# Score products of the second attention block as 32-row tiles, two heads and two banks at a time

**Trace summary.** How to read it: one execution, slowest core, us unless ns; L and a number is a source line. 1 busy time by engine, 2 the same in 40 slices (tenths; PEclk the granted TensorE clock), 3 DMA queues, 4 the chain that set the end, 5 groups by cost and what they waited for, 6 DMA issues and landing times.

```text
span 346.2 us, 8225 instructions; the slowest of 8 cores (338.3 to 346.2 us)
## 1 busy us (share of the span) xinstructions
PE 321.9 (93%) x2624; PEld 240.2 (69%) x2624; DVE 228.6 (66%) x611; ACT 240.0 (69%) x1099; POOL 136.1 (39%) x307
## 2 busy tenths in 40 slices
PE   0389999999999999999999969999999999999995
PEld 0156766777677777777777647878877777877674
DVE  1755657988889888888888644422366666666673
ACT  1018748998899988899988934321687777777771
POOL 6651212744556566555634477113211330222000
PEclk9999999999999999999999989999999999999997
DMA  6970000000000000000000000000000000000000
GB/s 149 291 265 1 3 1 2 3 6 2 2 2 2 3 1 3 1 2 2 4 0 2 3 1 0 2 0 2 1 1 2 11 12 0 12 11 1 9 11 22
DMA packets 3370, 7.34 MB, mean 21 GB/s; under 512 B 416, under 2 KB 2592, under 8 KB 3072
## 3 DMA queue, kind: packets, MB, share of 16 engines
q1 hardware_dynamic: 3328, 6.81, 6.8%
HBM read 6.16 MB, written 0.66 MB: 20 GB/s over the span
## 4 chain that ended last, share of the span: by engine, by line
PE 91%; DVE 3%; DMA 2%; ACT 2%; issue 1%; SPq 0%; DVEq 0%; ACTq 0%
PE bank L637 14%; PE bank L624 11%; PE bank L657 8%; PE bank L607 7%; PE bank L1352 5%; PE bank L1349 5%; PE bank L1365 4%; PE bank L590 3%; PE bank L938 3%; PE bank L1402 3%; DMA X<-in_x 2%; PE bank L620 2%; PE bank L1324 2%; PE bank L923 2%; PE bank L1435 2%; PE bank L1422 1%
## 5 line engine op out<-in xcount | busy, mean ns | idle before, releaser
L416 ACT ACTIVATE p_a<-bank,negmax_a 128x128 f32<-128x128 f32 (+1 forms) x320 | 112.2, 393 | 10.1 <-DVE negmax_a L489 10.0
L416 ACT ACTIVATION_READ_ACCUMULATOR p_a<-bank,negmax_a 128x1 f32 x320 | 75.6, 236 | 0.0
L489 DVE TENSOR_REDUCE negmax_a<-bank 128x4 f32<-128x512 f32 (+1 forms) x80 | 53.2, 666 | 6.2 <-PE bank L624 3.4
L637 PE MATMUL bank<-ident,p_a 128*128 128x128 f32 (+1 forms) x320 | 54.3, 295 | 0.3 <-ACT pT_a L425 0.3
L1137 ACT ACTIVATE p_l<-bank,negmax_l 128x116 f32<-128x116 f32 (+1 forms) x128 | 44.5, 354 | 7.7 <-DVE negmax_l L1203 6.6
L1203 DVE TENSOR_REDUCE negmax_l<-bank 96x2 f32<-96x256 f32 (+1 forms) x64 | 26.3, 410 | 28.4 <-PE bank L1349 15.4
L624 PE MATMUL bank<-kT_a,qT_a 32*128 32x128 f32 (+1 forms) x256 | 44.5, 300 | 0.0
L624 PEld LDWEIGHTS bank<-kT_a,qT_a 32*128 32x128 f32 x256 | 35.4, 201 | 12.4 <-issue 12.2
L637 PEld LDWEIGHTS bank<-ident,p_a 128*128 128x128 f32 (+1 forms) x320 | 35.0, 144 | 12.9 <-issue 10.1
L657 PE MATMUL bank<-pT_a,vpad_a 128*32 128x128 f32 (+1 forms) x640 | 34.8, 291 | 0.0
L425 ACT ACTIVATE pT_a<-bank 128x512 f32<-128x512 f32 (+1 forms) x48 | 30.2, 630 | 6.1 <-PE bank L637 6.1
(11 more groups left out here) (179 smaller groups left out, 717.7 us busy)
## 6 DMA issues: line engine op xcount, KB each, us to landing
ff_pack_sb<-in_ff_pack SPq DMA_DIRECT2D x1, 1685.0 KB, 15.1
last_pack_sb<-in_last_pack SPq DMA_DIRECT2D x1, 1360.0 KB, 18.2
self_pack_sb<-in_self_pack SPq DMA_DIRECT2D x1, 640.0 KB, 9.4
VEC<-in_vectors SPq DMA_DIRECT2D x1, 640.0 KB, 11.9
out<-yt_l SPq DMA_DIRECT2D x8, 80.0 KB, 1.6
X<-in_x SPq DMA_DIRECT2D x1, 480.0 KB, 8.2
cross_pack_sb<-in_cross_pack SPq DMA_DIRECT2D x1, 480.0 KB, 10.9
ctxT<-in_ctxT SPq DMA_DIRECT2D x1, 360.0 KB, 10.3
```

The source lines that it names most:

```text
L416: last = act.activation(p[:, u, c, 128 * k:128 * k + nk], score_bank(j, c)[:, 128 * k:128 * k + nk], ACT.Exp, bias=negmax[:, 4 * c + k:4 * ...
L489: dve.tensor_reduce(negmax[:, 4 * c:4 * c + 4], src, AX.X, ALU.max, negate=True).then_inc(s_reduced, 1)
L637: last = pe.transpose(PT[(u + c) % 2][0:nk, 128 * k:128 * k + N], p[:, u, c, 128 * k:128 * k + nk], M.ident[:, :])
```

**Old kernel.**

| | kernel before |
|---|---|
| time, median of three runs | 343.43 us |
| profiled execution, slowest core | span 346.2 us |
| the other cores of it | 338.3 to 340.2 us |
| PE busy | 321.9 us (93%) |
| DVE busy | 228.6 us (66%) |
| ACT busy | 240.0 us (69%) |
| POOL busy | 136.1 us (39%) |

**Computes.**

```python
query = hidden_states @ Wq                    # 128 x 160
keyt  = enc @ Wk                              # 116 x 160
valt  = enc @ Wv
hs = _mha(query, keyt, valt)                  # 8 heads, softmax over 116 keys
ca_q1 = jnp.einsum('btc,th->bch', ca, Wq_ca)  # 96 x 160
ca_q1 = ca_q1[:, indices, :]                  # 96 rows spread to 128
ca_hs1 = _mha(ca_q1, residual, residual)      # 8 heads, softmax over 128 keys
ca_q2 = ca_hs1 @ Wq
ca_k2 = ca @ Wk_ca
ca_v2 = ca @ Wv_ca
ca_hs2 = _mha(ca_q2, ca_k2, ca_v2)
out = (hs + ca_hs2) @ Wout + b_out + residual
```

**Change tried.** The four masked copies of `caq` and of the keys go, and with them GpSimd's step. Each score product takes only the 32 rows of its head. One call of `scores` now makes two chunks, one for each bank, in alternation, and waits until both banks have been read. The calls of TensorE's order are merged in pairs; the orders of the other engines keep their places.

```diff
-    caq = sb("caq", [128, B, 4, C])
+    caq = sb("caq", [128, B, C])
-    keys, kB = sb("keys", [128, S2 * NE]), sb("kB", [128, 2, 4, S2 * NE])
+    keys = sb("keys", [128, 2, S2 * NE])
...
         for r in range(4):
-            sp.dma_start(caq[32 * r + DL:32 * r + DL + CA, :, r, :], d["ca"]).then_inc(caq_loaded, 16)
+            sp.dma_start(caq[32 * r + DL:32 * r + DL + CA, :, :], d["ca"]).then_inc(caq_loaded, 16)
...
-        def place_blocks(j):
-
-            pool.wait_ge(qk_ready, j + 1)
-            if j >= 2:
-                pool.wait_ge(s_done, NCH * (j - 1))
-            shape = [128, 4, S2 * NE]
-            pool.tensor_tensor(kB[:, j % 2, :, :], keys[:, :].unsqueeze(1).broadcast_to(shape),
-                               M.quad[:, :].unsqueeze(2).broadcast_to(shape), ALU.mult).then_inc(blocks_ready, 1)
...
-            at(place_blocks, i + 2)
...
-            if j >= 1:
-                act.wait_ge(blocks_ready, j)
             act.activation(qk[:, j % 2, :], PRJ[:, 0:S2 * T2], ACT.Copy, scale=scale)
-            act.activation(keys[:, :], PRJ[:, S2 * T2:S2 * T2 + S2 * NE], ACT.Copy).then_inc(qk_ready, 1)
+            act.activation(keys[:, j % 2, :], PRJ[:, S2 * T2:S2 * T2 + S2 * NE], ACT.Copy).then_inc(qk_ready, 1)
...
-        def scores(j, c):
-            n = NCH * j + c
+        def scores(j, pair):
+
+            n = NCH * j + 2 * pair
             if n == 0:
                 pe.wait_ge(caq_loaded, 64)
             if n >= 2:
-                pe.wait_ge(p_ready, n - 1)
-            if c == 0:
+                pe.wait_ge(p_ready, n)
+            if pair == 0:
                 pe.wait_ge(qk_ready, j + 1)
-            if c == 4:
-                pe.wait_ge(blocks_ready, j + 1)
-            bank, r, u = S[c % 2], c % 4, j % 2
-            if c < 4:
-                last = pe.matmul(bank[0:C, 0:256], caq[:, j, r, :], qk[:, u, :], start=True, stop=True)
+            u = j % 2
+            if pair < 2:
+                for e in range(2):
+                    r = 32 * (2 * pair + e)
+                    pe.matmul(S[e][0:C, 0:256], caq[r:r + 32, j, :], qk[r:r + 32, u, :], start=True, stop=True,
+                              tile_position=(r, 0)).then_inc(s_done, 1)
             else:
                 for s in range(S2):
-                    last = pe.matmul(bank[:, 128 * s:128 * s + NE], qk[:, u, T2 * s:T2 * s + N],
-                                     kB[:, u, r, NE * s:NE * s + NE], start=True, stop=True)
-            last.then_inc(s_done, 1)
+                    for e in range(2):
+                        r = 32 * (2 * (pair - 2) + e)
+                        last = pe.matmul(S[e][:, 128 * s:128 * s + NE], qk[r:r + 32, u, T2 * s:T2 * s + N],
+                                         keys[r:r + 32, u, NE * s:NE * s + NE], start=True, stop=True,
+                                         tile_position=(r, 0))
+                        if s == 1:
+                            last.then_inc(s_done, 1)
...
                 scores(0, 0)
-                scores(0, 1)
                 between(pe)
             at(turn_p, i, 0)
             at(weighted, i - 1, 3)
             at(turn_p, i, 1)
-            at(scores, i, 6)
             at(turn_p2, i - 1)
-            at(scores, i, 7)
+            at(scores, i, 3)
             at(turn_p, i, 2)
             at(weighted2, i - 1)
             at(weighted, i, 0)
+            at(turn_rec1, i)
             if i != -1:
                 at(scores, i + 1, 0)
-            at(turn_rec1, i)
-            if i != -1:
-                at(scores, i + 1, 1)
             at(project_qk, i + 2)
-            at(scores, i + 1, 2)
             at(weighted, i, 1)
-            at(scores, i + 1, 3)
+            at(scores, i + 1, 1)
             at(project_out, i - 1)
             at(turn, i + 3)
             at(turn_rec, i)
...
             at(turn_p, i, 3)
             if i != -2:
                 at(project_v, i + 2)
-            at(scores, i + 1, 4)
-            at(scores, i + 1, 5)
+            at(scores, i + 1, 2)
             at(weighted, i, 2)
```

**Effect.** New time over old: 1.146, so slower.

The changed kernel took 396.02 us (median of four runs, 392.95 to 401.57), beside 345.42 us for the kernel before. The ratio is 1.146, with a 95% interval from 1.129 to 1.162: slower by 15%. The forecast was 335 us.

The account below looks back on a forecast made before the run. TensorE was taken to bound the second block at 12.17 us per item. Tiles take off 1.9, part comes back, net 1.2 us; over seven periods 8.4, and 343.4 less 8.4 gives 335 us, range 328 to 341.

Parts of the forecast that it names:

- GpSimd's step: Making the masked keys goes, but GpSimd is busy only 2.79 of 12 us and off the path.
- two tiles in different rows run side by side: Second block's score products: two heads in different array rows may overlap, taking off 40%, 1.9 us per item.
- 4.9 us of busy time: Time per item that the two score lines are busy, from 39.3 us in all; the 40% was taken off this.
- part of it would come back: A pair of heads waits until both banks are read, leaving about 1.2 us per item of the 1.9 saved.
- coupled banks: Four rounds of 2.55 us take 10.2 us per item; TensorE's surplus work between two pairs adds to it.
- net at full clock: Second block: about 10.9 to 11 us per item, 1.2 us less than the 12.17 before.
- seven periods: The saving of 1.2 us per item counted over seven periods, 8.4 us in all.
- way to the other side: Row tiles do not overlap, matmuls cost the same, coupled banks add about 0.5 us per item: 347 us.

Follow-up runs that it names:

- full-depth fillers: Changed kernel plus one useless 128-row matmul, 256 columns, ahead of each group of transposes of p; 429.49 us, beside 347.06 for the kernel before.

**Why the prediction was wrong.**

**The main cause is TensorE's clock, and the forecast had no term for it.** Every time in the sum came from rows at a granted clock of 1.00, and the forecast took it, without saying so, that the changed kernel would keep that clock. It did not: in the second block the granted clock fell to 0.50 (1.2 of 2.4 GHz) for most of the time, and an item took 20.06 us there, against 12.17 before and 11.56 in the stretches where the changed kernel still had 1.00. With the 128-row products put back and the pairs of the change kept, the second block ran at 1.00, but for 3.4 to 6.8 us at its start on three of eight cores, and the kernel took 353.57 us, beside 348.53 for the kernel before. With the 32-row products alone, in the old order and with the old waits, it took 416.59 us. So nearly all of the loss comes from the 32-row tiles, and about 5 us from the pairs and the new order.

**What the engine did when the clock fell.** The first fall, at 244 to 250 us, comes where the first block ends and TensorE pauses for the exponentials, for up to 1.2 us at a time. The pairs lengthen these pauses (before, the one that was recorded is 0.26 us), and the kernel with full-depth pairs has them too, up to 1.1 us; there three of eight cores fell, and they came back within 6.8 us. With the 32-row products alone the pause was 0.53 us, and all eight cores fell. After that the engine was not idle by the profile: TensorE counts as busy for 20.00 of 20 us at 0.50, and for 19.85 of 20 at 1.00 in the kernel with full-depth pairs. One core of the changed kernel fell again at 290.7 and 318.0 us, with no pause over 0.16 us before it. The Trainium skill (TensorE: Matmul & The Clock Gate, Part 1) says that the clock has these two levels and that a monitor of how busy TensorE has been chooses between them. The two levels agree with the 0.50 and 1.00 of the traces; the busy time of the profile did not tell which one came. What told was whether the matmuls use 32 or 128 rows of the array. One useless matmul of 32 rows ahead of each group of transposes left all eight cores at mean clocks of 0.772 to 0.786 in the profiled execution; the same matmul over 128 rows brought seven of the eight to 0.902 or more, and 26 of 32 cores over four executions to 0.874 or more. Six of the 32 stayed near 0.80, for a reason that was not found, and so that kernel took 429.49 us. At least three quarters of the multiplications in the 128-row score products of the kernel before are by zero, and with them the clock held at 1.00. The 32-row products here are all tiles, so depth and addressing by tiles are not told apart.

**That two tiles in different rows run side by side was right, and the term for it too large.** The forecast took 1.9 us per item off for it. At full clock the four pairs of an item take about 2.5 us up to the next start (0.61, 0.60, 0.64 and 0.63), and 3.8 us as 128-row products in the same order, so the saving is about 1.4 us. The forecast had started from 4.9 us of busy time, which counts the drawn-out ends of matmuls as well. The Trainium skill (TensorE: Matmul & The Clock Gate, Part 3) says that tiles in different row groups run concurrently, which the 0.64 us for a pair against 0.97 us agrees with.

**That part of it would come back was right; where it came back was not.** The forecast had 0.7 us per item for the coupled banks. The pairs with full-depth products took 12.44 us per item against 12.17, so waiting for both banks costs 0.27 us. From there the tiles bring it to 11.56, which is 0.88 and not 1.4 us. The other 0.5 us is lost in the products next to the tiles: the one behind a pair of the `ca` branch takes 0.41 us up to the next start against 0.32 behind a full-depth pair, and the one ahead of a main pair 0.53 against 0.44. The weight load behind the `ca` pair no longer starts ahead of its matmul: 277.59 and 277.60 us, where the full-depth pair is followed by a load at 281.73 and a matmul at 281.94. About 0.1 of the 0.5 us shows up as a longer wait for the exponentials; what the rest is was not tried. Together that is 0.8 us per item given back.

**A cost outside the items had no term either.** Where the first block ends and the second one goes on alone, the pairs cost 2.4 us once (8.46 us between two score products against 6.02): TensorE pauses there for 0.95 and 1.10 us, against 0.26 before.

**The net at full clock was forecast at 1.2 us per item and measured at 0.61.** Over seven periods that is 4.3 us instead of 8.4. Had the clock held, an estimate from these rows is 345.4 less 4.3 and plus 2.4, or between 343 and 344 us: hardly a gain, above the range of 328 to 341 that was given, and nothing like the loss that came.

**The way to the other side was the wrong one.** The forecast named tiles that do not overlap, at 347 us. They do overlap; and nothing in it led to 396.

**GpSimd's step** was said to be off the path. The runs bear that out as far as they go: in the kernel that keeps the masked keys and takes the pairs, no wait of another engine between 281 and 293 us is put down to GpSimd. No run takes its step away alone.

**What to carry to other kernels.**

A matmul padded with zeros to full depth is not only waste: here TensorE kept 2.4 GHz with it, and cutting it to the 32 rows of its head saved 0.61 us per item at full clock and made it 7.9 us longer at half (20.06 against 12.17). Before replacing full-depth matmuls by row tiles in a stretch, count what else in it has full depth, give the clock a rival of its own in the forecast, and read the granted clock of that stretch first thing afterwards. Look for places where one stage of the kernel ends and another goes on alone: a wait that costs 0.27 us in the midst of other work cost 2.4 us there, and there the clock first fell. On several cores the slowest one sets the time, so a kernel whose clock holds on seven of eight cores has gained nothing.

**What the runs showed of the hardware that was not expected.**

- The granted clock fell to 0.50 with TensorE busy for 20.00 of 20 us by the profile, and how often depended on which products were 32-row tiles: with none of the score products so the kernel took 353.57 us, with those of the last four chunks of an item (the main branch) 356.03, with those of the first four (the `ca` branch) 365.52, though these are 8 of the 24 score instructions of an item and the others 16.
- 32-row tiles alone do not bring the clock down everywhere: the first block has 256 matmuls of 32 rows (L624), and the page of the changed kernel, which is that of its slowest core, shows 9 in all its slices of the clock there. In that block they stand among other work than in the second one; which part of it keeps the clock up was not tried.
- The same program went either way from core to core: with full-depth fillers one core took 354.0 us at a mean clock of 0.972, another 427.3 us at 0.800.
- The clock can fall in the midst of unbroken work and come back in it: on one core of the changed kernel it was 0.50 from 290.7 to 297.5 us and 1.00 from there to 318.0, with no pause over 0.16 us.
- At half clock an item grew from 11.56 to 20.06 us, by a factor of 1.74 and not 2. The single steps stretch by different factors: a pair of `ca` tiles took 0.60 us up to the next start at 1.00 and 1.10 at 0.50, eight products of 32 columns 0.36 and 0.59.
